# Moving the pair fetch to SP, the second unit's loads, the attention tile's bank, the ranks and the mask

**Profile.** One profiled execution on the slowest core, in us unless ns is written; L12 is line 12 of the kernel. 1 busy time (PEld: TensorE's weight loads), 2 busy tenths in 40 slices (PEclk: granted clock), 3 DMA queues, 4 the chain that ended last, 5 costly groups with the idle time before them and its releaser, 6 DMA issues.

```text
span 1699.4 us, 21321 instructions
## 1 busy us (share of the span) xinstructions
PE 1469.2 (86%) x6315; PEld 735.2 (43%) x6316; DVE 885.3 (52%) x2398; ACT 510.5 (30%) x1042; POOL 519.5 (31%) x502
## 2 busy tenths in 40 slices
PE   6993999999999988998989728988897988988887
PEld 4551333344333324554545314544454544544443
DVE  4975998887888726785867522222222222222221
ACT  4651457666666671111112201010100100110100
POOL 0000000000000000002021476666676666766672
PEclk9995999999999999998999859999998988998999
DMA  7768000400400005657565312333233333333332
GB/s 222 226 192 206 5 4 5 103 5 8 109 4 5 5 18 144 181 163 144 170 157 156 95 33 50 55 55 57 50 61 51 52 57 53 60 52 52 59 60 34
DMA packets 114500, 136.74 MB, mean 80 GB/s; under 512 B 26702, under 2 KB 76374, under 8 KB 114422
## 3 DMA queue, kind: packets, MB, share of 16 engines
q1 hardware_dynamic: 88582, 96.19, 21.7%
q0 software_dynamic: 23792, 38.14, 13.1%
q10 hardware_dynamic: 2048, 1.46, 0.3%
HBM read 86.97 MB, written 48.83 MB: 80 GB/s over the span
## 4 chain that ended last, share of the span: by engine, by line
PE 67%; another core or an unknown queue 11%; issue 7%; DVE 7%; ACT 3%; DMA 3%; SPq 1%; ACTq 0%; DVEq 0%; POOL 0%; POOLq 0%
PE psum L1051 25%; PE psum L1062 11%; PE psum L960 8%; PE psum L942 7%; PE psum L922 6%; PE psum L871 3%; DVE arena L1236 3%; PE psum L1034 2%; PE psum L1023 1%; DMA arena<-arena 1%; PE psum L945 1%; ACT arena L707 1%; DMA attn_cur<-attn_rows 1%; PE psum L864 1%
## 5 line engine op out<-in xcount | busy, mean ns | idle before, releaser
L1051 PE MATMUL psum<-arena,xg_t 128*128 (+2 forms) x1648 | 551.7, 491 | 37.3 <-DVE xg_t L1213 28.0
L1051 PEld LDWEIGHTS psum<-arena,xg_t 128*128 128x128 f32 x1648 | 327.5, 204 | 220.7 <-issue 80.5
L1236 DVE TENSOR_REDUCE arena<-psum 128x1 f32<-128x512 f32 (+3 forms) x640 | 348.3, 603 | 79.0 <-PE psum L925 44.9
L779 ACT ACTIVATE arena<-psum 128x512 f32<-128x512 f32 (+3 forms) x640 | 305.4, 535 | 196.2 <-PE psum L945 103.8
L623 POOL DMA_INDIRECT table<-const,slot_i x64 | 62.6, 978 | 900.5 <-DVE slot_i L1420 882.2
L651 POOL DMA_INDIRECT xq<-xn_rows,quad_rows x284 | 272.0, 958 | 87.3 <-issue 87.0
L1316 DVE TENSOR_TENSOR act_sb<-psum,silu 128x352 f32<-128x352 f32 x103 | 54.1, 525 | 448.1 <-ACT silu L829 257.1
L1062 PE MATMUL psum<-arena,act_t 128*128 (+3 forms) x618 | 283.4, 594 | 4.2 <-ACT act_t L807 2.7
L942 PE MATMUL psum<-arena 99*128 99x512 bf16 (+3 forms) x640 | 214.6, 351 | 22.5 <-DMA arena<-arena 19.4
L922 PE MATMUL psum<-arena 96*128 96x512 bf16 (+3 forms) x640 | 218.5, 358 | 15.5 <-DVE arena L1236 13.7
L829 ACT ACTIVATE silu<-psum 128x352 f32<-128x352 f32 x103 | 47.8, 464 | 574.1 <-PE psum L1051 299.5
(11 more groups left out here) (138 smaller groups left out, 953.9 us busy)
## 6 DMA issues: line engine op xcount, KB each, us to landing
arena<-qk_parts SPq DMA_DIRECT2D x48, 256.0 KB, 7.6
arena<-in_w SPq DMA_DIRECT2D x64, 176.0 KB
arena<-in_x SPq DMA_DIRECT2D x32, 256.0 KB, 4.5
x<-in_x SPq DMA_DIRECT2D x32, 256.0 KB, 3.3
xn_rows<-xg SPq DMA_DIRECT2D x32, 256.0 KB
xq<-xn_rows SPq DMA_DIRECT2D x128, 64.0 KB, 2.1
out_rows<-y_sb SPq DMA_DIRECT2D x32, 256.0 KB
qk_parts<-arena SPq DMA_DIRECT2D x16, 384.0 KB, 3.4
```

Source lines behind the costliest of these rows:

```text
L779: nc.scalar.activation(probs[:, at_b % PS, d * P:], psum[:, NA + at_b % NBK, 0:CH - d * P], ACT.Exp, scale=float(HD) ** -0.5).then_inc(s_e, 1)
L1051: i = nc.tensor.matmul(psum[:, bank + k % 2, 0:w], xg_t[:, k % 2, c, :], rhs, start=c == 0, stop=c == DC - 1)
L1236: nc.vector.tensor_reduce(m_raw[:, n % 2, u, i, j:j + 1], psum[:, at_a % NA, 0:w], AX.X, ALU.max).then_inc(s_ar, 1)
```

**Timings so far.**

- median of three runs: 1701.79 us (1699.56 to 1709.62)
- the profiled execution, its own time: 1701.34 us
- its span in the profile: 1699.4 us
- PE busy: 1469.2 us (86%)
- DVE busy: 885.3 us (52%)
- POOL busy: 519.5 us (31%)
- ACT busy: 510.5 us (30%)
- routed stage, 71 blocks: 1002 to 1687 us

**Reference program.**

```python
x = x + attention(layernorm(x))
x = x + moe(layernorm(x))

def attention(x):
    cq = gelu(x @ CQ_w.T + CQ_b);  ckv = gelu(x @ CKV_w.T + CKV_b)
    Q = gelu(rope(x @ CQR_w.T + CQR_b));  K = gelu(rope(x @ CKR_w.T + CKR_b))
    V = ckv @ CV_w.T + CV_b
    scores = einsum('bhqd,bhkd->bhqk', Q, K) / sqrt(16)      # -inf above the diagonal
    return softmax(scores) @ V @ OUT_w.T + OUT_b

def moe(xt):                                                  # xt: 4096 x 512
    s = sigmoid(xt @ gate_w.T);  top, idx = top_k(s, 2)
    top = 2.5 * top / (top.sum(-1) + 1e-20)
    y_e = (silu(xt @ w1[e]) * (xt @ w3[e])) @ w2[e]           # each expert e, hidden size 352
    return sum over the two experts of top * y_e + (silu(xt @ sw1) * (xt @ sw3)) @ sw2
```

**Change tried.**

1. The pair fetch goes from POOL to SP. For each block SP reads the block's first table row from SBUF into a register (`start_i`, computed by DVE) and issues four DMAs of 32 x 8 numbers at that address. POOL's L640 and the row numbers `block_i` are gone.
2. The second unit's loads stand behind the row maxima on SP: its `stack_q` after the first maxima, its `stack_k` and values after the second, and five loads of x after the third.
3. The transposed attention tile and the ranks use PSUM bank 0; `at` no longer waits for the copy of the attention tile.
4. Groups are chosen and ranked sooner, the block list is computed before the last result of the shared expert, and POOL spreads the table's scatters of the first groups over steps (`PUT_AT`), two a step.
5. The mask matmul is gone. On a diagonal, DVE adds a mask that is now 512 columns wide and takes the maximum by one `tensor_tensor_reduce`, which the order below shows as two instructions.
6. Weights are loaded by fewer DMAs of 128 partitions in place of four of 32, and the normalised rows are written in the order in which they are gathered.

```diff
+COUNT_AT = {12: 0, 20: 1, 27: 2, 29: 3, 31: 4}
+PUT_AT = {0: 12, 1: 20, 2: 27}
...
-            load_unit(1)
             for item in plan:
                 if item[0] == "TR":
...
                                  m_rows[n % 2][0:3 * G, :]).then_inc(s_mld[n % 2], 16)
+                    if n < 2:
+                        load_unit(1, (n,))
+                    if n == 2:
+                        for k in range(XR - 1):
+                            sp.dma_start(x1[:, k, :], rows(io["x"], k)).then_inc(s_xr[k], 16)
...
+            def load_pairs(n, k):
+
+                if k >= NQ:
+                    sp.wait_ge(s_qr, n - NQ + 1)
+                r = sp.value_load(start_i[0:1, bass.ds(n, 1)], min_val=0, max_val=(TABLE - P) // QP)
+                for i in range(QP):
+                    sp.dma_start(block_quads[i * QW:(i + 1) * QW, k % NQ, :], quads[bass.ds(r, QW), :]).then_inc(s_pairs[k % NQ], 16)
+
+            sp.wait_ge(s_idx, 1)
+            sp.wait_ge(s_put, 16 * TOP_K * NT)
+            run_steps(sp, NB, load_pairs, NQ)
...
+                    if g in PUT_AT:
+
+                        pool.wait_ge(sh["up"], PUT_AT[g] + (tt - t0) * min(m, 8 if g < 2 else 3) // m)
...
-                if n < NB - NQ:
-                    load_pairs(n + NQ)
                 if n >= 2:
                     scatter(n - 2)
...
-                    nc.scalar.copy(attn_t[:, k % 2, :], psum[:, 5, HP:]).then_inc(s_toe, 1)
+                    nc.scalar.copy(attn_t[:, k % 2, :], psum[:, 0, HP:]).then_inc(s_toe, 1)
...
-                    if shared:
-                        pe.wait_ge(s_toe, min(n + 5, NT) if isinstance(n, int) else n + 5)
...
                 def step(n, k):
+                    if shared and n in COUNT_AT:
+                        ranks(COUNT_AT[n], min(n + 3, NT))
...
-                    if diagonal:
-                        ins = nc.tensor.matmul(psum[:, bank, w - P:w], identb, cbf("mask"), start=False, stop=True)
...
-                    nc.vector.tensor_reduce(m_raw[:, n % 2, u, i, j:j + 1], psum[:, at_a % NA, 0:w], AX.X, ALU.max).then_inc(s_ar, 1)
+                    scores, top_of = psum[:, at_a % NA, 0:w], m_raw[:, n % 2, u, i, j:j + 1]
+                    if u == c:
+                        ins = nc.vector.tensor_tensor_reduce(scores, scores, cbf("mask")[:, CH - w:], 1.0, NEG, ALU.add, ALU.max, top_of)
+                    else:
+                        ins = nc.vector.tensor_reduce(top_of, scores, AX.X, ALU.max)
```

More of the change, by code:

```diff
@@ L58 @@
 CONST_W = CONST["spare_pairs"][0]
-CB = {n: (i * P, (i + 1) * P) for i, n in enumerate(("ident", "mask", "mask_t", "before", "ones"))}
+CB = {n: (i * P, (i + 1) * P) for i, n in enumerate(("ident", "mask_t", "before", "ones"))}
+CB["mask"] = (4 * P, 4 * P + CH)
+NCB = CB["mask"][1]
 def constants():
@@ L79, in constants @@
     put("spare_pairs", spare.reshape(P, -1))
-    cb = np.zeros((P, 7 * P), np.float32)
-    cb[:, 0:P] = np.eye(P)
-    cb[:, P:2 * P] = np.where(np.arange(P)[None] > np.arange(P)[:, None], NEG, 0)
-    cb[:, 2 * P:3 * P] = np.where(np.arange(P)[:, None] > np.arange(P)[None], NEG, 0)
-    cb[:, 3 * P:4 * P] = np.arange(P)[:, None] < np.arange(P)[None]
-    cb[:, 4 * P:] = 1
+    cb = np.zeros((P, NCB + 2 * P), np.float32)
+    put_b = lambda n, v: cb.__setitem__((slice(None), slice(*CB[n])), v)
+    put_b("ident", np.eye(P))
+    put_b("mask_t", np.where(np.arange(P)[:, None] > np.arange(P)[None], NEG, 0))
+    put_b("before", np.arange(P)[:, None] < np.arange(P)[None])
+    put_b("ones", 1)
+    put_b("mask", np.where(np.arange(CH)[None] - (CH - P) > np.arange(P)[:, None], NEG, 0))
+    cb[:, NCB:] = 1
     inv = 1.0 / 10000.0 ** (np.arange(0, C, 2, dtype=np.float32) / np.float32(C))
@@ L323, in program @@
         per_b = sb("per_b", [P, 3 * NB])
-        block_i = sb("block_i", [P, NB], i32)
         eid_i = sb("eid_i", [1, NB], i32)
@@ L434, in load_x, with load_unit @@
                     sp.dma_start(x_in[n % 2][:, t, :], x_chunk[n][:, t, :]).then_inc(s_x[n % 2], 16)
-            def load_unit(u):
+            def load_unit(u, sides=(0, 1)):
                 b, g = u // NG, u % NG
-                for which, stack in enumerate((stack_q[g], stack_k[g])):
+                for which in sides:
+                    stack = (stack_q, stack_k)[which][g]
                     for r, term in enumerate(TERMS):
@@ L666, in _ @@
             pool.wait_ge(sh["xte"], NT)
-            for n in range(NQ):
-                load_pairs(n)
             gather(0)
@@ L1075, in step @@
                     up(n, k, expert(n))
-                    if shared and n in COUNT_AFTER:
-                        ranks(COUNT_AFTER[n], min(n + 3, NT))
                     if k >= 1:
@@ L1087, in experts, with ranks @@
                 at(count - 1, count - 1)
+                if shared:
+                    ranks(len(GROUPS) - 1, NT)
                 down(count - 1, count - 1, expert(count - 1))
-            def ranks(g, fronts):
+            def ranks(g, turns):
                 t0, m = GROUPS[g]
                 pe.wait_ge(s_sel, g + 1)
-                pe.wait_ge(s_x1, fronts)
+                pe.wait_ge(s_toe, turns)
                 if g >= 1:
@@ L1337, in step @@
                 def step(n, k):
-                    if shared and n - 1 in COUNT_AFTER:
-                        slots(COUNT_AFTER[n - 1])
+                    if shared and n in COUNT_AT:
+                        slots(COUNT_AT[n])
                     if shared and k < count - 2:
@@ L1357, in experts @@
                         step(n, n)
-                    slots(COUNT_AFTER[count - 1])
-                    for part in range(3):
-                        choose(len(GROUPS) - 1, part)
+                    choose(len(GROUPS) - 1, 2)
+                    slots(len(GROUPS) - 1)
+                    block_list()
                 else:
@@ L1423, in slots @@
                 i.then_inc(s_slot, 1)
-            experts(sh, NT, True, XR)
-            slots(len(GROUPS) - 1)
-            count, blocks, ends, zero = (per_e[:, i * E:(i + 1) * E] for i in range(4))
-            eid, start, block_slot = (per_b[:, i * NB:(i + 1) * NB] for i in range(3))
-            over_b = lambda a: a.rearrange("p (a e) -> p a e", a=1).broadcast_to([P, NB, E])
-            chain(nc.vector.memset(zero, 0.0))
-            chain(nc.vector.tensor_scalar(per_ei[:, :], psum[:, 7, GT * E:(GT + 1) * E], float(P - 1), None, ALU.add))
```

110 lines of the change are left out of this document (49 added, 61 removed).

**After the run.** New time over old: 0.896, so faster.

The changed kernel takes 1523.7 us (median, 1521.7 to 1529.4), the kernel before 1702.2: a ratio of 0.896, with a 95% interval of 0.894 to 0.898. The prediction was 1544 us within 1490 to 1610.

| stage (from, to) | before | after | difference | forecast |
|---|---|---|---|---|
| start to the shared stage's first up-projection | 647.3 | 623.1 | -24.2 | -11 |
| to the end of its last down-projection | 325.7 | 313.2 | -12.5 | -31 |
| gap to the first routed up-projection | 29.5 | 18.0 | -11.5 | -5 |
| routed blocks to the end of the span | 696.9 | 567.9 | -129.0 | -110 |

A forecast was written before the change was run, and what follows sets the result against it. PE was the engine to follow, held up in the routed stage by POOL's series of indirect DMAs. The terms -14 + 8 - 5 - 31 - 5 - 110 = -157 took 1701.3 to 1544 us, range 1490 to 1610.

The forecast's parts named there:

- Pair fetch: Routed blocks: without POOL's pair load a block takes 8.1 us instead of 9.65, 110 us less (57 to 143).
- long series: Routed stage: POOL issuing indirect DMAs without a pause, twelve in the late case, taken to make PE's completions reach others late.
- Second unit's stacks: Start of attention: the first maxima's transfer goes ahead of SP's other loads, so the first score starts about 14 us sooner.
- Fused mask: Attention: PE loses 256 mask matmuls, DVE pays 0.20 us a diagonal; 8 us more early, 5 us less elsewhere.
- +8 us for the first chunks: Attention up to 200 us, where DVE ends last: some 40 diagonals of masks on DVE cost 8 us more.
- Shared stage: Shared expert with routing: 15 us less from the bank change, 16 us less from spread table scatters, together 31 us less.
- The gap: Before the routed blocks: SP's fetch replaces POOL's four first pair loads and the last group is chosen sooner, 5 us less.
- Rival 1: Routed blocks: only the pair load's issue time is saved, 8.40 us a block, 89 us less, total 1565 us; chance 0.12.
- 2: Routed blocks: PE stays held up at 8.85 us a block, 57 us less, total 1597 us; chance 0.15.
- 4: Routed stage: the unnamed wait is not POOL's doing, the stage stays at 685 us, total 1654 us; chance 0.05.
- 3: Attention: the mask makes DVE the bound at 0.49 us a diagonal, total 1604 us; chance 0.12.
- 5: Routed blocks: the register-addressed fetch sets the pace, 10.8 us a block at 2.5 us a DMA, total 1736 us; chance 0.06.

**Why the prediction came out right in its sum, and where its steps failed.**

**Pair fetch: the mechanism held, the size was off.** The term was 71 x (9.65 - 8.1) = 110 us; it measured 129. The step that failed is the choice of 8.1: the prediction allowed for some hold-up at a pause near 1 us, since six DMAs and 0.94 us gave 8.85. With five DMAs and 0.97 us there is none, and a block is 7.64, the lower bound. The prediction had only an order of events in the trace; the sixth DMA put back, and the memset that took its time and did not hold PE up, show POOL's indirect DMAs as the cause. The prediction's words for it, "long series", remain open: the runs do not separate the break between two series from the mean spacing of the DMAs. Why PE's completions come late beside such a series, no run shows.

The rule of the Trainium skill that the prediction weighed ("DMA: Bandwidth & Descriptors", "Issuing engines are not separate DMA queues": only the sequencer's issue time is saved) would have given 89 us in this stage. The runs differ from it: the fetch was worth 129 there, and a memset of 1.13 us in its place cost 14.

**Second unit's stacks: the term was too small.** 14 us was only the transfer. The maxima had been copied by 144.65 and their transfer was issued at 151.59, behind the other loads on SP's own queue; those 7 us were left out. Of the transfer's 14.36 us 2.4 remain (144.35 to 146.70), so the start came forward by 19.4 us. Undoing it gave 18.6 us.

**Fused mask: DVE's cost was put too high.** The forecast had the mask at 3 us of loss in all, 8 at the start less 5 elsewhere; undoing it cost 12.6. 0.20 us a diagonal was taken; the durations add up to 0.16, but with the overlap DVE's busy time rose by some 0.03, and DVE did not become the bound. It was busy for 85.2 of the 100 us from 300 on, not 99.4. The +8 us for the first chunks did not come: attention as a whole won 24.2 us, 19.4 of them at its start. "VectorE: DVE Perf Modes" of the Trainium skill, in "Two Vector instructions with no wait between them", says that an operation that also writes out its accumulator is two instructions, and the trace agrees, with 256 accumulator reads of 0.141 us.

**Shared stage: a step failed.** "The choice is one step older, so I cost it at nothing" was wrong. In the last groups the choice is made in the step just before the ranks, after the up-projection of that step, its silu and its product; PE has only the down-projection to do meanwhile, and then stands. The prediction's price for this, 1 us at each of six places, was too low: it was 16.5 us at four, and 2.6 more in the two slowed up-projections. The rest of the term held: 8.66 us a step (8.8 forecast), undoing the bank cost 13.4 us (15 forecast), and undoing the spread 20.6 (16 forecast).

**The gap** gave 11.5 us, not 5, and not by what the forecast gave as its main ground. With the pair fetch alone moved, and the four pair loads gone from POOL, the gap was 30.6 us against 29.5. So the 11.5 come from the other parts, the last group's earlier choice, its ranks ahead of the last down-projection and the earlier block list; which of them, was not tested.

**Rivals.** Rival 1 (8.40 us a block), 2 (8.85) and 4 (the wait is not POOL's) fell with the timeline and the sixth DMA; 3 with the mask; 5 too: SP issued the first sixteen DMAs with their register loads in 9.22 us, 2.3 us a block where 4.4 was taken, and later it waits for DVE's row numbers.

**What to carry to other kernels.**

A wait that the profile can't name may have its cause on an engine that isn't on the chain: lay the engines' timelines beside each other and look for what starts and ends with the wait. An engine that issues DMAs and has slightly more work than the bottleneck's period can cost far more than the difference, as POOL's six DMAs did here (8.19 us of work against 7.64, and 9.65 us a block). Bring it below that period, or spread its DMAs out, and measure what the spreading does. A sum of durations is not what an engine pays when its records overlap: take the change of its busy time. When a step is moved earlier, check what it consumes: the producer must have moved by as much.

**What was not expected of the hardware.**

More work on POOL made a kernel faster: 0.6 us more of memset a block, 1654.5 to 1625.3 us. A break of 0.68 us behind every six indirect DMAs changed the time by 3 us only (1657.4 to 1654.5), one of 1.31 us ended the hold-up. And the second instruction of the fused mask, 0.141 us by its record, hardly costs DVE anything, because the next instruction starts with it.
